# First-half biases of layer 1 added by ScalarE in an attention-pooling kernel

## What was changed

The first half has no bias matmuls any more. Four matmuls before the first tile make the biases of the first half in float32, one activation adds the layer's own bias (loaded into `b1c`) and puts them into the table `Ct`, and the first Silu becomes four, each of 200 columns with a column of `Ct` as its bias. The parts in DRAM and in `cb1` are half as wide. TensorE multiplies 18 times zeros ahead of its first work. The masks of six tiles rather than four are made in place; the store of the other masks moves, in SyncE's program, from ahead of the slots to behind the loads of the group that is issued at slot 3, and token loads are issued ahead of mask loads. Six counts of TensorE's loop are kept in registers, which are advanced once a turn. Two terms of the second network's first layer move behind a part of the last scores.

```diff
-M_DIRECT = 2 * TM
+M_DIRECT = RM * TM
...
+            for b in range(2):
+                for m in range(2):
+                    at = 64 * b + 32 * m
+                    sp.dma_start(b1c[at:at + 32, :],
+                                 params[0:1, K_B1 + AH2 * m:K_B1 + AH2 * m + AH2].rearrange("o k -> k o").unsqueeze(0)
+                                 .to_broadcast([4, AH2, 1]), allow_slow_non_contiguous=True).then_inc(b1c_in, 16)
...
-            sp.wait_ge(mask_ready, 1)
-            for c in range(2):
-                sp.dma_start(mask_dram[c].rearrange("n t m -> t n m"),
-                             Mc[c:P:2].rearrange("p a g b m -> p (a g) (b m)")).then_inc(mask_stored, 16)
             for s in range(NT):
-                if s % TM == 0 and 2 * TM <= s + TM < NT:
-                    if s + TM >= RM * TM:
-                        sp.wait_ge(sc_done, s + 2 * TM - RM * TM)
+                if RX <= s + 3 < NT:
+                    sp.wait_ge(ttr_done, s + 4 - RX)
+                    load_x(s + 3)
+                if s % TM == 0 and M_DIRECT <= s + TM < NT:
+                    sp.wait_ge(sc_done, s + 2 * TM - RM * TM)
                     if s + TM == M_DIRECT:
                         sp.wait_ge(mask_stored, 32)
                     load_masks(s // TM + 1)
-                if RX <= s + 3 < NT:
-                    sp.wait_ge(ttr_done, s + 4 - RX)
-                    load_x(s + 3)
...
+                if s == TW:
+                    sp.wait_ge(mask_ready, 1)
+                    for c in range(2):
+                        sp.dma_start(mask_dram[c].rearrange("n t m -> t n m"),
+                                     Mc[c:P:2].rearrange("p a g b m -> p (a g) (b m)")).then_inc(mask_stored, 16)
...
+            act.wait_ge(b1c_in, 4 * 16)
+            act.wait_ge(ct_done, 1)
+            nc.scalar.activation(Ct[:], sc[:, 0:2, 0:2 * NT], ACT.Identity, bias=b1c[:, 0:1]
+                                 ).then_inc(ct_ready, 1)
+            act.wait_ge(ct_ready, 1)
...
-                        nc.scalar.activation(G1[:, s % 2, a].rearrange("p (n m) -> p n m", n=2), x1[:, :, 0:W2C],
-                                             ACT.Silu).then_inc(silu1_done, 1)
+                        if a == 0:
+                            for r in range(2):
+                                for c in range(2):
+                                    last = nc.scalar.activation(
+                                        G1[:, s % 2, 0, r * W2C + c * L:r * W2C + c * L + L], x1[:, r, c * L:c * L + L],
+                                        ACT.Silu, bias=Ct[:, r, 2 * s + c:2 * s + c + 1])
+                            last.then_inc(silu1_done, 1)
+                        else:
+                            nc.scalar.activation(G1[:, s % 2, 1].rearrange("p (n m) -> p n m", n=2), x1[:, :, 0:W2C],
+                                                 ACT.Silu).then_inc(silu1_done, 1)
...
-                if s == 1:
+                if s == 2:
                     masks(2, 3)
-                if s == 2:
+                if s == 3:
                     masks(3, 4).then_inc(mask_ready, 1)
...
+            pe.wait_ge(idle_ready, 1)
+            for n in range(18):
+                mm(sc[:, n % 4, 0:192], idle[:, 0:P], idle[:], **whole)
...
+            for r in range(2):
+                for b in range(2):
+                    last = mm(sc[64 * b:64 * b + 64, r, 0:P], BDc[:, 64 * r:64 * r + 64], tT[:, b * P:b * P + P], **whole)
+            last.then_inc(ct_done, 1)
...
             def layer1_narrow(t, a):
 
-                for b in range(2):
-                    for m in range(2):
-                        at, col = 64 * b + 32 * m, 128 * a + 64 * b + 32 * m
-                        for r in range(2):
-                            mm(x1[at:at + 32, r, 0:W2C], cb1[64 * r:64 * r + 64, t // TC % RC, t % TC, col:col + 32],
-                               hot[64 * r:64 * r + 64, :], start=True, stop=False, skip_group_check=True)
...
+                if (per_turn, known) in kept:
+                    return kept[per_turn, known]
...
+                        head1(0, [3, 4]).then_inc(hid1_done, 1)
...
-                    pe.wait_ge(ttr_done, NT // 2 + T_HEAD[1])
-                    head1(0, [None, 0, 1, 2, 3, 4]).then_inc(hid1_done, 1)
+                    head1(0, [None, 0, 1, 2])
...
+                for (per_turn, _), register in kept.items():
+                    pe.reg_alu(register, register, per_turn, ALU.add)
```

More of the change, by code:

```diff
@@ L106, in build @@
 def build(nc, tokens_t, tokens_r, targets, lens, heads, params, cbig, chot, y_out):
-    bias1_dram = nc.dram_tensor("bias1_parts", (2, 2, PARTS, NT, 4 * 64), BF16).ap()
+    bias1_dram = nc.dram_tensor("bias1_parts", (2, 2, PARTS, NT, 2 * 64), BF16).ap()
     bias2_dram = nc.dram_tensor("bias2_parts", (2, 2, PARTS, 2 * NT, 64), BF16).ap()
@@ L149, in build @@
         cadd4 = sb("cadd4", [P, 4 * AH1])
-        Cf1 = sb("Cf1", [P, 2, 256])
-        C3a = sb("C3a", [P, 2, PARTS, 256], BF16)
+        Cf1 = sb("Cf1", [P, 2, P])
+        C3a = sb("C3a", [P, 2, PARTS, P], BF16)
+        Ct = sb("Ct", [P, 2, 2 * NT])
+        b1c = sb("b1c", [P, 1])
         Cf2 = sb("Cf2", [P, 2, 2, 2, 32])
@@ L176, in build @@
         warm = sb("warm", [P, 1])
+        idle = sb("idle", [P, 192], BF16)
         Mc = sb("Mc", [P, 2, 4, 2, 2 * L], BF16)
@@ L181, in build @@
         X = sb("X", [P, RX, COLS])
-        cb1 = sb("cb1", [P, RC, TC, 256], BF16)
+        cb1 = sb("cb1", [P, RC, TC, P], BF16)
         cb2 = sb("cb2", [P, RC, TC, P], BF16)
@@ L222, in build @@
         w2_in = sem("w2_in")
+        b1c_in, ct_done, ct_ready, idle_ready = (sem(n) for n in ("b1c_in", "ct_done", "ct_ready", "idle_ready"))
         first_w, bdc1_ready, c1_done = sem("first_w"), sem("bdc1_ready"), sem("c1_done")
@@ L465, in chain @@
                 dve.wait_ge(dve_chain, count[0])
+            nc.vector.memset(idle[:].bitcast(F32), 0.0).then_inc(idle_ready, 1)
             nc.vector.memset(cb1[:].rearrange("p k t m -> p (k t m)").bitcast(F32), 0.0).then_inc(zeroed, 1)
@@ L531, in _ @@
             dve.wait_ge(c1_done, 1)
-            chain(nc.vector.tensor_tensor(Cf1[:].rearrange("p r (v m) -> p r v m", v=4),
-                                          sc[:, :, 0:P].rearrange("p v (r m) -> p r v m", r=2),
-                                          cadd4[:].unsqueeze(1).unsqueeze(1).to_broadcast([P, 2, 4, 4 * AH1]), ALU.add))
+            chain(nc.vector.tensor_tensor(Cf1[:].rearrange("p r (v m) -> p r v m", v=2),
+                                          sc[:, 2:4, 0:P].rearrange("p v (r m) -> p r v m", r=2),
+                                          cadd4[:].unsqueeze(1).unsqueeze(1).to_broadcast([P, 2, 2, 4 * AH1]), ALU.add))
             chain(nc.vector.tensor_copy(C3a[:, :, 0], Cf1[:]))
@@ L737, in _ @@
             pe.wait_ge(bdc1_ready, 1)
-            for v in range(4):
+            for v in range(2, 4):
                 last = mm(sc[:, v, 0:P], tT[:, v * P:v * P + P], BDc[:, 0:P], **whole)
@@ L774, in layer1_narrow @@
                                 last = mm(x1[at:at + 32, r, c * L:c * L + L], weights(t, r, u, m, m + 1),
-                                          X[64 * r:64 * r + 64, t % RX, u * L:u * L + L], start=False, stop=c == 1,
+                                          X[64 * r:64 * r + 64, t % RX, u * L:u * L + L], start=True, stop=True,
                                           skip_group_check=True)
@@ L781, in layer1_wide @@
                 for b in range(2):
-                    col = 128 * a + 64 * b
+                    col = 64 * b
                     for r in range(2):
@@ L915, in wait_for_loads, with wait_for_biases @@
                     pe.wait_ge(w_in[s // TW % RW], spread)
+            def wait_for_biases(s, turn=None):
+                tokens, spread, biases = loads(s, turn)
                 if s < 2:
@@ L952, in slot @@
                     first_wait(turn)
+                    wait_for_biases(s, turn)
                     pe.wait_ge(silu1_done, evacuated)
@@ L985, in _ @@
                 slot(s)
+            kept = {}
+            for per_turn, known in [(12, 2 * TW - 3), (12, 2 * TW - 2), (12, 2 * TW), (16, 16 * (TW // RX + 1)),
+                                    (16 * NG, 16 * NG * loads_of_weights(1)), (64, loads_of_biases(1))]:
+                kept[per_turn, known] = pe.alloc_register(f"count_{per_turn}_{known}")
+                pe.reg_mov(kept[per_turn, known], known)
             with nc.Fori(0, turns, engines=[mybir.EngineType.PE]) as turn:
```

## The program it belongs to

```python
def dice(x, alpha):
    p = sigmoid(x)
    return p * x + (1.0 - p) * alpha * x

def din_attention(target, seq, length, p):
    t = broadcast_to(target[:, None, :], seq.shape)
    inp = concatenate([t, seq, t - seq, t * seq], axis=-1)
    h = dice(inp @ p['aW1'] + p['ab1'], p['aal1'])     # 64 -> 16
    h = dice(h @ p['aW2'] + p['ab2'], p['aal2'])       # 16 -> 8
    score = (h @ p['aW3'] + p['ab3'])[..., 0]
    score = where(arange(L)[None, :] < length[:, None], score, 0.0)
    return einsum('bl,bld->bd', score, seq)

emb = concatenate([user, pool1, target1, pool2, target2], axis=1)
# then dice, dice and a sigmoid: 80 -> 32 -> 16 -> 1
```

## The kernel as it stood

| What | Value |
|---|---|
| Median of three runs (lowest, highest) | 351.93 us (350.42, 353.75) |
| Profiled execution, its time and its span | 352.04 us, 350.2 us |
| Mean granted clock of TensorE | 0.978 of full speed |
| TensorE busy | 326.4 us, 93% |
| VectorE busy | 256.0 us, 73% |
| GpSimd busy | 180.0 us, 51% |
| ScalarE busy | 173.2 us, 49% |
| Mean of one Silu of 800 columns (line 418), of one of 400 (line 428) | 838 ns, 501 ns |
| Chain that ended last | TensorE 85%, VectorE 5%, DMA 4%, SyncE's queue 3%, ScalarE 1% |
| Line 868, the first layer of the second network, in that chain | 1% |

### One profiled run, no edit

The page is one execution under the profiler, slowest core; times in us unless marked ns, Lnnn a source line. Parts: engine busy times, 40 slices in busy tenths (PEclk is TensorE's granted clock), DMA queues, the critical chain, the costliest instruction groups (busy, mean ns, idle before and its releaser), DMA issues.

```text
span 350.2 us, 21263 instructions
## 1 busy us (share of the span) xinstructions
PE 326.4 (93%) x9062; PEld 214.6 (61%) x9062; DVE 256.0 (73%) x1267; ACT 173.2 (49%) x279; POOL 180.0 (51%) x206
## 2 busy tenths in 40 slices
PE   4789948799999999999999999999999999999974
PEld 3646614466666666666666666676676666666551
DVE  6889852567777787787777777777877777778771
ACT  1354422355555555555555555555555555555421
POOL 2618661545566655555775555566655553333310
PEclk9999996999999999999999999999999999999995
DMA  6655568985986978979699698797697788965000
GB/s 193 223 146 188 206 177 265 239 247 114 313 221 181 332 202 236 304 200 268 206 224 323 141 307 260 172 339 227 161 322 222 225 280 227 263 222 175 5 2 1
DMA packets 51116, 74.92 MB, mean 214 GB/s; under 512 B 36348, under 2 KB 38796, under 8 KB 51084
## 3 DMA queue, kind: packets, MB, share of 16 engines
q1 hardware_dynamic: 50224, 74.10, 72.6%
q10 hardware_dynamic: 860, 0.47, 0.5%
HBM read 66.30 MB, written 2.24 MB: 196 GB/s over the span
## 4 chain that ended last, share of the span: by engine, by line
PE 85%; DVE 5%; DMA 4%; SPq 3%; issue 1%; ACT 1%; DVEq 0%
PE x L800 17%; PE x L774 12%; PE x L827 12%; PE x L791 12%; PE sc L842 12%; PE sc L836 5%; PE x L784 5%; PE x L767 4%; PE x L818 3%; DVE junk L628 2%; DMA mask_rows<-Mc 2%; DVE Mc L504 2%; SPq L286 2%; DMA w<-in_params 1%; PE x L868 1%
## 5 line engine op out<-in xcount | busy, mean ns | idle before, releaser
L716 POOL TENSOR_TENSOR Hm<-H,M 128x800 f32<-128x800 f32 x64 | 110.5, 1726 | 142.5 <-issue 81.0
L418 ACT ACTIVATE G<-x 128x800 f32<-128x800 f32 x128 | 107.2, 838 | 124.0 <-PE x L774 118.3
L628 DVE CUSTOM_DVE_ANT_0 junk<-sc,X 128x200 f32<-128x200 f32 x512 | 151.6, 362 | 15.1 <-PE sc L842 15.1
L615 DVE SCALAR_TENSOR_TENSOR H<-x,ratio,G 128x400 f32<-128x400 f32 x128 | 75.2, 629 | 67.2 <-ACT G L428 67.2
L800 PE MATMUL x<-X,W 64*32 64x200 f32 x2048 | 90.6, 351 | 0.9 <-DVE H L615 0.9
L800 PEld LDWEIGHTS x<-X,W 64*32 64x32 f32 x2048 | 50.7, 143 | 42.1 <-issue 39.2
L428 ACT ACTIVATE G<-x 128x400 f32<-128x400 f32 x128 | 57.5, 501 | 27.7 <-PE x L827 27.7
L827 PE MATMUL x<-G,BD 64*32 64x400 f32 x1024 | 66.7, 503 | 0.0
L774 PE MATMUL x<-X,W 64*32 64x200 f32 x2048 | 64.7, 342 | 2.1 <-issue 2.1
L791 PE MATMUL x<-X,W 64*64 64x200 f32 x1024 | 54.9, 332 | 0.0
L842 PE MATMUL sc<-Hm,W3s 32*64 32x400 f32 x1024 | 54.6, 494 | 0.0
(11 more groups left out here) (104 smaller groups left out, 133.3 us busy)
## 6 DMA issues: line engine op xcount, KB each, us to landing
X<-in_tokens_t SPq DMA_DIRECT2D x64, 800.0 KB, 6.8
M<-mask_rows SPq DMA_DIRECT2D x30, 400.0 KB, 6.4
W<-Wc SPq DMA_DIRECT2D x160, 36.0 KB, 3.8
mask_rows<-Mc SPq DMA_DIRECT2D x2, 800.0 KB, 5.3
cb<-bias_parts SPq DMA_DIRECT2D x42, 4.5 KB
cb<-bias_parts SPq DMA_DIRECT2D x40, 9.0 KB
bias_parts<-C3a SPq DMA_DIRECT2D x2, 192.0 KB, 2.5
big<-in_cbig ACTq DMA_DIRECT2D x1, 333.5 KB, 3.1
```

The source lines that it names most:

```text
L418: nc.scalar.activation(G1[:, s % 2, a].rearrange("p (n m) -> p n m", n=2), x1[:, :, 0:W2C], ACT.Silu).then_inc(silu1_done, 1)
L615: nc.vector.scalar_tensor_tensor(out=H2[:, t % 2, half], in0=x2[:, b, 0:W2C], scalar=ratio[:, A_2:A_2 + 1], in1=G2[:, t % 2, half], op0=AL ...
L628: last = nc.vector.tensor_tensor_reduce(out=junk[:, u], in0=sc[:, 2 * c + a, b * L:b * L + L], in1=X[:, t % RX, u * L:u * L + L], scale=1. ...
L716: nc.gpsimd.tensor_tensor(Hm[:, t % 2], H2[:, t % 2], M2[:, t // TM % RM, t % TM], ALU.mult).then_inc(hm_done, 1)
```

## On the chip

The kernel now needs 1.6% more time.

The changed kernel takes 357.45 us (median of four runs, 357.04 to 358.69), against 352.31 us for the kernel before, measured beside it: a ratio of 1.0155, with a 95% interval of 1.0099 to 1.0211. It is slower by about 5 us. The profiled execution took 358.69 us, with a span of 356.9 us and a mean granted clock of 0.98.

The account below looks back on a forecast made before the run. TensorE was taken to bound the kernel, busy for 93% of the span. Slots 6, stall 6, zeros 2 and end 1 us, with nothing for counts in registers, sum to 15 us, so 337 us, range 329 to 345.

Parts of the forecast that it names:

- The step that failed: First half's Silu on ScalarE: four of 200 columns were to take about 1.02 us, priced from pairs without bias columns.
- 9 us had been counted for the other parts of the change: Gains expected outside the slots: 6 us from the stall at tile 6, 2 from zeros ahead, 1 at the end.
- 6 us for the slots: Bias matmuls removed from each of 64 tiles: 0.10 us of their 0.17 counted as kept, 6 us in all.
- just when line 784 starts: Each slot: ScalarE's four Silus would end at about 206.9, as line 784, which waits for them, starts.
- The slower outcome: Four Silus without overlap hold line 774 back 0.3 us a slot, mask store stalls a token load: about 357 us; 0.03.
- The bias matmuls: First half's eight in each slot, line 767: 0.17 us a slot, 10.9 us over 64 tiles, removed.
- The stall on the biases of tile 6: TensorE's 6.0 us wait goes, with about 2 us of slow matmuls behind it; 6 of the 8 counted.
- Zeros ahead: Zeros multiplied in the first microseconds raise the clock earlier, where the first tile's line 774 took 1.58 us: 2 us.
- The end: Two of five terms of line 868 (1% of the chain) move behind the first scores: 1 us.

## Review

### Why the prediction was wrong

The kernel got slower because a Silu that reads its bias from a column takes about 0.09 us more than one without. With four such Silus in a slot, ScalarE takes 1.38 us for the first half, where one Silu took 0.84, and TensorE, which may not write the second half into the same PSUM tile before, waits 0.39 us in almost every slot, 25.2 us in all. A slot grew from 4.69 to 4.89 us. With the bias columns alone taken away, and the four Silus kept, the kernel took 337.2 us instead of 357.45.

- **The step that failed** was that "four of 200 should take about 1.02 us", four Silus of 200 columns. That was worked out from Silus without a bias column, and for those it holds: four of them took 1.03 us, and the slot with them 4.54 us instead of the 4.67 us with bias matmuls and one Silu, so 0.13 us were kept where 0.10 had been counted. That the kernel with them took 337.2 us, against a predicted 337, is luck in the sum: 9 us had been counted for the other parts of the change, which alone, with the bias matmuls and the single Silu put back, gave 5.8 (346.1 us), and 6 us for the slots, where taking out the bias matmuls, with four plain Silus, gave 8.9. What the step left out was the operand. An instruction took 428 ns with it and 342 without (200 columns), 591 and 501 (400 columns). Because the end of the Silus had been forecast "just when line 784 starts", which is the second half's bias matmuls, there was no slack, and all that was mis-sized went into the slot.

- **A row for it was there.** ScalarE's timeline of the kernel before has, ahead of the first tile, eight activations of 192 columns that read their scale from a column of `big`:

```profile
13.05 2.88 ACT L405 ACTIVATE W<-Wc,big 128x192 f32<-128x192 f32 x8 [5.18 <-POOL Wc L679]
...
18.18 1.48 ACT L405 ACTIVATE W<-Wc,big 128x192 f32<-128x192 f32 x4
```

  That is 0.36 us for each, back to back, so four would be priced at 1.44 us, near the 1.38 measured. It is another function, with a scale and not a bias from a column, and has no plain row beside it: enough to doubt the 1.02 us, not to tell the cause.

- **What a page says.** The Trainium skill, in the page "ScalarE: Activation LUTs", section "What ACT_TABLE_LOAD costs", states that each per-partition pointer operand adds about 93 ns to an activation; the runs here agree, with 86 and 90 ns. The same passage would put four back to back at an estimated 4 x (280 + 0.833 x 200) - 3 x 93 ns, about 1.51 us; the trace has 1.38 us, and it decides.

- **The slower outcome was named, at its time, for another reason.** The prediction's strongest way to slower, with 0.03 for any outcome slower by over 1%, was four Silus that don't overlap, 4 x 0.33 us, holding the second half's bias matmuls back by 0.3 us, together with a token load that stalls: 357 us. The wait for the Silus was rightly placed and nearly its size, 0.39 us. Its cause was not: the four do overlap (4 x 428 ns would be 1.71 us), and it is the column that makes them long. No token load shows up among TensorE's waits. That the time agrees is luck.

- **The bias matmuls: right in size.** The prediction gave them 0.17 us a slot, 10.9 us in 64 tiles. Taking them out, with a single Silu in place, brought the slot from 4.67 to 4.51 us and the time from 346.1 to 336.8 us. The bias columns gave back more than that gain.

- **The stall on the biases of tile 6: gone, as forecast, with less left over.** It was 6.0 us, and 6 of an estimated 8 us were counted. The changed kernel is 4.0 us ahead at tile 9, and 3.7 us with the other parts of the change alone. In the changed kernel a wait of 2.98 us with no releaser in the profile stands in the same tile, and the matmuls behind it are again slow (line 818, the second half, takes 1.87 us, against 0.87 in a steady slot). The prediction had no term for such waits; the last section shows what the traces say of them.

- **Zeros ahead: no gain to be seen, instead of 2 us.** The zeros multiplied ahead of the first work ran from 1.02 to 4.08 us, and the six matmuls behind them took 1.46 us, as before; the first tile's narrow half took 1.60 us, against 1.58. No run took the zeros out alone.

- **The end: 1 us forecast for the split of the second network's first layer, not shown.** With the other parts of the change alone, from the last narrow half to the end took 22.5 us instead of 23.65. But the last term of that layer began 14.55 us after the last narrow half, against 14.51 before: the split moved nothing there. The 1.1 us lie behind it, in rows that ran faster, as these two, before and then with the other parts alone:

```profile
342.30 1.07 PE L878 MATMUL sc<-h,M2h 128*64 128x240 f32 x4
```

```profile
337.24 0.63 PE L886 MATMUL sc<-h,M2h 128*64 128x240 f32 x4
```

  TensorE's granted clock was 0.65 and 0.50 in the stretches from 341 to 343 and from 343 to 345 us before, where 0.50 is 1.2 GHz, and 1.00 from 337 to 339 us in that run. Ahead of the fall before the change TensorE had waited 1.15 us for the pooled sums. With the four Silus made one again, their biases left out and the same split, it had no such wait, but the clock fell all the same (0.50 from 327 to 329 us), and the end took 23.6 us; in the changed kernel it took 23.5.

### What to carry to other kernels

Price an instruction from a row with the same operands, not only with the same operation and columns: a per-partition bias column cost each Silu here about 0.09 us, and cutting one activation into several to feed each its own column pays that for each piece. When an engine is given longer work in place of another's matmuls, work out the end of the new work against the moment the other engine needs it, and if the two coincide, treat the sum as open rather than as a gain. Several changes in one diff can hide each other: here a gain of 5.8 us and one of 9.3 us lay under a loss of 20.3 us.

### What the runs showed of the hardware that was not expected

Waits of TensorE that the profile puts down to "issue", in the first turn of its loop, are in every kernel here. The longest are 1.69 us at 66.98 before, 2.98 us at 50.86 in the changed kernel, and 3.41, 2.70 and 3.25 us in the changed kernel with its four Silus made one, left without bias columns, or made two with one column each; with all of the change but the biases on ScalarE there are three, of 1.79, 1.46 and 2.66 us. In the changed kernel the wait falls between the first and the second of four matmuls between which the program waits for nothing.

The traces point to the loading of instructions, though no run tried it. A DMA queue that the profile labels "instruction" (q8) moves blocks of 16 KB, and each of these eight waits ends 1.3 to 1.6 us after such a block is through, though not every block is followed by a wait: in the changed kernel the block runs from 51.25 to 52.35 us and the wait ends at 53.84; with one Silu it runs from 50.68 to 51.93, and the wait ends at 53.29. Between 80 and 300 us, in the later turns, the queue moves no block in any of the six traces, and TensorE has no such wait. In the kernel before, one block ran from 49.07 to 50.23 us, under the wait of 6.0 us for the biases. So a part of that wait may have covered one for instructions, which the change then laid bare.

The column of granted clock did not show the slow first tile. In the stretch from 14 to 21 us of the changed kernel it is 1.00, that is 2.4 GHz, while line 801 takes 1.60 us for what takes 0.88 in a steady slot; in the stretch from 53 to 61 us, after the wait, it is 0.60, a mean over its two levels (1.2 and 2.4 GHz), and the matmuls are slow as well:

```profile
14.00:21.00 7.00, 4.49 (x70) 2.01 (x68) 6.52 (x27) 5.30 (x14) 3.87 (x7) 1.00 0.41 77
53.00:61.00 8.00, 7.16 (x128) 3.80 (x131) 2.38 (x16) 2.03 (x5) 1.88 (x3) 0.60 1.01 276
```

These are windows of the changed kernel: the stretch and its length in us, then busy time and instructions of TensorE, its weight loads, VectorE, ScalarE and GpSimd, then granted clock, DMA share and GB/s. For the slow stretches here, the durations of like rows were the surer sign.
